# B, C and dt projected with the image tiles on two partition halves, with a new start and a new order of the queues

**Profile.** The page is one execution under the profiler, slowest core; times in us unless marked ns, Lnnn a source line. Parts: engine busy times, 40 slices in busy tenths (PEclk is TensorE's granted clock), DMA queues, the critical chain, the costliest instruction groups (busy, mean ns, idle before and its releaser), DMA issues.

```text
span 4274.7 us, 116348 instructions
## 1 busy us (share of the span) xinstructions
PE 3972.1 (93%) x44558; PEld 3394.3 (79%) x44558; DVE 3975.5 (93%) x7357; ACT 3319.1 (78%) x5252; POOL 3529.8 (83%) x2566
## 2 busy tenths in 40 slices
PE   0279999999999999999999999999999999999996
PEld 0268888888888888888888888888888888888886
DVE  8789999999999999999999999999999999999992
ACT  0068888888888888888888888888888888888884
POOL 0158898898889889888888988988898898889885
PEclk9989999999999999999999999999999999999998
DMA  9301111111111111111111111111111111111111
GB/s 393 136 20 39 39 39 40 38 39 46 39 38 39 39 39 39 45 40 37 41 39 39 39 44 35 41 42 38 39 39 41 36 41 44 39 39 39 40 29 34
DMA packets 115201, 213.40 MB, mean 50 GB/s; under 512 B 20064, under 2 KB 86496, under 8 KB 111584
## 3 DMA queue, kind: packets, MB, share of 16 engines
q1 hardware_dynamic: 114656, 205.97, 15.4%
HBM read 155.57 MB, written 50.33 MB: 48 GB/s over the span
## 4 chain that ended last, share of the span: by engine, by line
PE 67%; DVE 15%; issue 9%; POOL 4%; ACT 3%; DMA 1%; DVEq 0%; POOLq 0%; SPq 0%; ACTq 0%
PE shared L1118 18%; PE conv L1118 13%; PE shared L1157 10%; PE shared L1198 4%; PE shared L1208 4%; PE shared L1287 4%; PE ybank L1252 3%; PE ybank L1232 3%; PE shared L1265 3%; PE shared L1135 3%; DVE acc L839 2%; DVE yboth L787 2%; POOL S L448 2%; POOL R L405 2%; PE shared L1218 2%
## 5 line engine op out<-in xcount | busy, mean ns | idle before, releaser
L405 POOL TENSOR_TENSOR R<-dAs,cst 128x1024 fp32r<-128x1024 f32 x384 | 731.4, 1905 | 347.8 <-DVE sm L941 280.7
L839 DVE SCALAR_TENSOR_TENSOR acc<-conv,wcv,acc 128x504 f32<-128x504 f32 x1152 | 817.2, 727 | 51.3 <-ACT acc L608 27.2
L843 DVE SCALAR_TENSOR_TENSOR acc<-conv,wcv,acc 128x504 f32<-128x504 f32 x1152 | 817.0, 732 | 6.8
L474 POOL TENSOR_TENSOR yboth<-ya,yboth 128x512 f32<-128x512 f32 x384 | 496.1, 1292 | 79.8 <-ACT ya L547 79.4
L428 POOL TENSOR_TENSOR L<-L,G 128x512 f32<-128x512 f32 x384 | 493.7, 1292 | 3.2 <-ACT L L662 3.1
L967 DVE TENSOR_TENSOR yboth<-ybank,Xboth 64x512 f32<-64x512 f32 (+1 forms) x576 | 396.1, 688 | 103.3 <-PE ybank L1252 91.4
L481 POOL TENSOR_TENSOR ylo<-yboth,yhi 128x768 fp32r<-128x768 f32 x256 | 470.9, 1850 | 8.0 <-ACT yhi L556 8.0
L608 ACT ACTIVATE acc<-conv,bcv,wcv 128x512 f32<-128x512 f32 x384 | 297.2, 774 | 155.9 <-DVE acc L869 155.9
L1118 PE MATMUL conv<-xhi,win_lo 128*128 128x512 f32 x1152 | 369.7, 429 | 32.6 <-DVE acc_bc L843 13.4
L547 ACT ACTIVATE ya<-shared,bet,gam 128x512 f32<-128x512 f32 x384 | 299.2, 779 | 118.9 <-POOL yboth L474 78.3
L439 POOL TENSOR_TENSOR Xboth<-Xboth,dt 128x1024 f32<-128x1024 f32 x192 | 366.2, 1907 | 10.8 <-ACT Xboth L628 5.3
(11 more groups left out here) (131 smaller groups left out, 10634.6 us busy)
## 6 DMA issues: line engine op xcount, KB each, us to landing
xt<-in_x_channels_dram SPq DMA_DIRECT2D x64, 768.0 KB, 4.2
xres<-in_x_dram SPq DMA_DIRECT2D x512, 96.0 KB, 2.4
out_dram<-xres SPq DMA_DIRECT2D x512, 96.0 KB, 2.2
yboth<-in_x_channels_dram SPq DMA_DIRECT2D x8, 2048.0 KB, 9.8
acc<-in_x_channels_dram SPq DMA_DIRECT2D x8, 2048.0 KB, 9.7
Xboth<-in_x_channels_dram SPq DMA_DIRECT2D x8, 2048.0 KB, 9.7
yboth<-in_L_conv_W_in_dram SPq DMA_DIRECT2D x2, 790.0 KB, 9.1
Xboth<-in_W_out_dram SPq DMA_DIRECT2D x1, 1152.0 KB, 8.4
```

Source lines behind the costliest of these rows:

```text
L405: pool.tensor_tensor(R[:, :, :, :].rearrange("p s h l -> p (s h) l"), a, tri.unsqueeze(1).to_broadcast([128, 16, W]), ALU.mult).then_inc(s ...
L474: pool.tensor_tensor(yz[:, m], ya[:, :], yz[:, m], ALU.mult).then_inc(sem["yp"], 1)
L839: return dve.scalar_tensor_tensor(out=a[:, :, 1:W], in0=s3[:, :, 0:W - 1], scalar=weight(ky, 0), in1=a[:, :, 1:W], op0=ALU.mult, op1=ALU.add)
L843: return dve.scalar_tensor_tensor(out=a[:, :, 0:W - 1], in0=s3[:, :, 1:W], scalar=weight(ky, 2), in1=a[:, :, 0:W - 1], op0=ALU.mult, op1=A ...
```

**Timings so far.**

| what | before |
|---|---|
| median of three runs | 4277.09 us |
| the profiled execution, its own time | 4276.6 us |
| its span in the profile | 4274.7 us, mean granted clock 0.991 |
| PE busy | 3972.1 us (93%), 44558 instructions |
| PE weight loads busy | 3394.3 us (79%) |
| DVE busy | 3975.5 us (93%) |
| ACT busy | 3319.1 us (78%) |
| POOL busy | 3529.8 us (83%) |
| one tap of the convolution on DVE (128x504) | 727 to 732 ns |
| the same for B and C (48x504) | 723 to 728 ns |
| one table load on ACT | 1283 ns |

**Computes.**

```python
# x: (8, 64, 64, 384); H = W = 64; D_INNER = 768, NHEADS = 12, HEADDIM = 64, D_STATE = 16, chunk = 64 tokens
def _gn(v, G=32, eps=1e-5): ...            # group norm over image and group, no affine
zxbcdt = xf @ W_in                         # 384 -> 768 (z) + 768 (x) + 16 (B) + 16 (C) + 12 (dt)
dt = softplus(zxbcdt[..., D_INNER + CONV_DIM:] + dt_bias)
xBC = silu(conv3x3_depthwise(xBC, W_conv) + b_conv)      # over x, B and C channels, 'SAME'
y, _ = ssd_minimal_discrete(x_inner * dt[..., None], A[None, None, :] * dt, B_state, C_state, CHUNK)
y = y + x_inner * D_param
y = layer_norm(y) * gamma + beta
y = (y * silu(z)) @ W_out
out = x + layer0(_gn(x))
```

**Modification.** B, C and dt are projected as three more column groups of the convolution input (`project_halves`): the tokens of even image pairs go to partitions 0 to 47 (with dt between B and C), those of odd pairs to partitions 64 to 111, in 256 columns. The convolution of B and C, their SiLU and their accumulators then take 112 partitions by 256 instead of 48 by 512. dt is copied out of the bank (`take_dt`) and transposed to tokens by two transposes (`dt_tokens`).

At the start the weights are split by ScalarE and GpSimd behind the first two blocks of the input; W_out is loaded after the last block; the last block comes in four parts. Row 0 is normalised on VectorE in three pieces, and its taps write the accumulators directly, so nothing is cleared and three of six taps are left out in row 0. The last row leaves out the work for a row after it.

The orders of all five queues and of the shared banks are new. In ScalarE's order the functions change between SiLU and Exp six times in a step where they changed eight times. The functions shown here are called where the kernel's loop shows them; only PE's order is shown.

```diff
+HALF, TOKH = 64, TOK // 2
+BCR, DTR = HALF + BCP, HALF + DT0 + NH
+WBC = 2 * DI + HALF
+WIN = WBC + BCR
...
-        wbc = sb("wbc", [128, KC, NBC])
-        bctok = sb("bctok", [128, PR, 128])
...
+        xc_bc = sb("xc_bc", [BCR, TOKH])
+        bcC = [sb(f"bcC{n}", [BCR, TOKH]) for n in range(2)]
+        dtv = sb("dtv", [DTR, TOKH])
...
+        wst = [v[:, 0:2 * DI] for v in (xt[:, :, :].rearrange("p k n -> p (k n)"), spare[1], xt[:, :, :].rearrange("p k n -> p (k n)"))]
+        wtail = ya[:, 0:KC * (W_in.shape[1] - 2 * DI)].rearrange("p (k n) -> p k n", k=KC)
+        wost = yboth[:, 0:MT * C].rearrange("p (m n) -> p m n", n=C)
+        tails = [(0, NS, WBC + B0), (NS, 2 * NS, WBC + C0), (2 * NS, 2 * NS + NH, WBC + DT0)]
...
-            for k in range(2):
-                sp.dma_start(wst[k], W_in[128 * k:128 * k + 128, :]).then_inc(s_wst[k], 16)
-            sp.dma_start(wost, W_out.rearrange("(m p) n -> p m n", p=128)).then_inc(s_wout, 16)
...
+                parts = TAIL if n == NBLOCK - 1 else 1
...
+            for n in range(NBLOCK):
                 if n == 2:
-                    sp.wait_ge(s_wsplit, 2)
-                    sp.dma_start(wst[2], W_in[256:384, :]).then_inc(s_wst[2], 16)
-                    sp.wait_ge(s_wosplit, 2)
-                if n == 3:
+                    for k in range(2):
+                        sp.dma_start(wst[k], W_in[128 * k:128 * k + 128, 0:2 * DI]).then_inc(s_wst[k], 16)
+                    sp.dma_start(wtail, W_in[:, 2 * DI:].rearrange("(k p) n -> p k n", p=128)).then_inc(s_wtail, 16)
...
+            sp.wait_ge(s_stat, B * (NBLOCK - 2))
+            sp.dma_start(wost, W_out.rearrange("(m p) n -> p m n", p=128)).then_inc(s_wout, 16)
...
+            for k in range(KC):
+                pool.wait_ge(s_whi, k + 1)
+                pool.tensor_tensor(win_lo[:, k, 0:2 * DI], wst[k], win_hi[:, k, 0:2 * DI].bitcast(F32), ALU.subtract).then_inc(s_wsplit, 1)
...
+            act.wait_ge(s_init, 4)
+            for k in range(KC):
+                act.wait_ge(s_wst[k], 16)
+                act.activation(win_hi[:, k, 0:2 * DI], wst[k], ACT.Copy).then_inc(s_whi, 1)
+            act.wait_ge(s_wtail, 16)
+            for a, b, at in tails:
+                act.activation(win_hi[:, :, at:at + b - a], wtail[:, :, a:b], ACT.Copy).then_inc(s_whi, 1)
...
-            def take_bc(t):
+            def take_dt(t):
 
                 if not t.exists():
                     return
-                wait(act, "dtT_mm", t, 1)
-                wait(act, "cv_mm", t.back(1), 1)
-                src = bank_of("dtT", 0, t)[:, 0:PR * NBC].rearrange("p (a n) -> p a n", a=PR)[:, :, 0:2 * NS]
-                act.activation(bctok[:, :, 0:64].rearrange("p a (s n) -> p a s n", s=2)[:, :, :, 0:NS],
-                               src.rearrange("p a (s n) -> p a s n", s=2), ACT.Copy).then_inc(sem["bct"], 1)
+                wait(act, "cv_mm", t, 1)
+                wait(act, "dtT_mm", t, 0)
+                act.activation(dtv[:, :], conv_bank(t, BC)[0:DTR, 0:TOKH], ACT.Copy).then_inc(sem["dtv"], 1)
...
-                act.activation(bcC, xc_bc[C0:C0 + NS, :], ACT.Silu).then_inc(sem["bc_act"], 1)
+                for n, at in enumerate((0, HALF)):
+                    last = act.activation(bcC[n][at:at + NS, :], xc_bc[at + C0:at + C0 + NS, :], ACT.Silu)
+                last.then_inc(sem["bc_act"], 1)
...
-            for k in range(KC):
...
-                    dve.tensor_copy(wout_hi[:, :, :], wost).then_inc(s_wosplit, 1)
...
-                    dve.tensor_copy(win_hi[:, k, at:at + b - a], wst[k][:, a:b]).then_inc(s_wsplit, 1)
...
-            dve.memset(acc[:, 1], 0.0).then_inc(s_init, 1)
-            dve.memset(acc_bc[:, 1], 0.0).then_inc(s_init, 1)
...
-                ins = dve.tensor_scalar(acc[:, 0, m], acc[:, 1, m], bcv[:, m:m + 1], None, ALU.add)
...
+            x0 = [xt[:, k].rearrange("p (b w) -> p b w", w=W) for k in range(KC)]
+            for k in range(KC):
+                s = gn_s[:, k].unsqueeze(2).to_broadcast([128, B, W])
+                dve.tensor_tensor(x0[k], x0[k], s, ALU.mult).then_inc(s_x0scaled, 1)
+            for k in range(KC):
+                dve.wait_ge(s_x0scaled, k + 1)
+                s = gn_t[:, k].unsqueeze(2).to_broadcast([128, B, W])
+                last = dve.tensor_tensor(x0[k], x0[k], s, ALU.add)
+                if k < KC - 1:
+                    last.then_inc(s_x0, 1)
+            last.then_inc(sem["xn"], 2)
...
+                if t.first() and k < 6:
+                    if k == 1:
+                        wait(dve, "cv_mm", t, o + 1)
+                        dve.tensor_scalar(this, src, weight(1, 1), bias, ALU.mult, ALU.add).then_inc(sem["tap"], 2)
+                    elif k == 3:
+                        wait(dve, "tap", t, 6 * o + 2)
+                        left(a3, 1).then_inc(sem["tap"], 2)
+                    elif k == 5:
+                        wait(dve, "tap", t, 6 * o + 4)
+                        right(a3, 1).then_inc(sem["tap"], 2)
+                    return
+                if t.last() and k >= 6:
+                    return
...
+            def project_halves(dst, par):
+
+                n = 0
+                for wt, xv in ((win_lo, xhi), (win_hi, xlo), (win_hi, xhi)):
+                    for k in range(KC):
+                        pairs = xv[:, par, k].rearrange("p (a f n) -> p f a n", f=2, n=128)
+                        for f in range(2):
+                            col = WBC - HALF * f
+                            last = pe.matmul(dst, wt[:, k, col:col + BCR], pairs[:, f], start=(n == 0), stop=(n == 6 * KC - 1))
+                            n += 1
+                return last
...
-                        tok = slice(128 * p + 64 * i, 128 * p + 64 * i + 64)
-                        pe.matmul(bank[64 * i:64 * i + 64, 64 * p:64 * p + 64], bcB[:, tok], bcC[:, tok], start=True, stop=True)
-                for p in range(PR):
-                    at = 256 + BCP * p
-                    last = pe.transpose(bank[:, at:at + BCP], xc_bc[:, 128 * p:128 * p + 128], cst[0:BCP, IDENT:IDENT + BCP])
+                        tok = slice(128 * (p // 2) + 64 * i, 128 * (p // 2) + 64 * i + 64)
+                        pe.matmul(bank[64 * i:64 * i + 64, 64 * p:64 * p + 64], xc_bc[:, tok], bcC[p % 2][:, tok], start=True, stop=True)
+                for a in range(PR // 2):
+                    at = 256 + 128 * a
+                    last = pe.transpose(bank[:, at:at + BCR], xc_bc[:, 128 * a:128 * a + 128], cst[0:BCR, IDENT:IDENT + BCR])
...
-            def bc_channels(t):
-
+            def dt_tokens(t):
                 if not t.exists():
                     return
-                wait(pe, "bct", t, 1)
-                wait(pe, "tapb", t, -2)
-                for p in range(PR):
-                    last = pe.transpose(conv_bank(t, BC)[:, 128 * p:128 * p + 128], bctok[:, p], ident)
-                last.then_inc(sem["cv_mm"], 1)
-
-            def bc_dt_tokens(t):
-
-                if not t.exists():
-                    return
                 bank = wait_free(pe, t, "dtT", 0)
-                wait(pe, "xn", t, 2)
-                for p in range(PR):
-                    for k in range(KC):
-                        last = pe.matmul(bank[:, NBC * p:NBC * p + NBC], xt[:, k, 128 * p:128 * p + 128], wbc[:, k], start=(k == 0), stop=(k == KC - 1))
+                wait(pe, "dtv", t, 1)
+                settle(pe)
+                for a in range(PR // 2):
+                    last = pe.transpose(bank[:, 128 * a:128 * a + DTR], dtv[:, 128 * a:128 * a + 128], cst[0:DTR, IDENT:IDENT + DTR])
...
             for j, k, n, t, r, q, o in steps():
                 y_transposed(q, 0)
+                b_and_c(r)
+                y_transposed(q, 1)
                 conv_input(t, 1)
-                y_transposed(q, 1)
+                decay_matrix(r, 1)
+                c_channels(r, 0)
                 y_transposed(q, 2)
-                c_channels(r, 0)
-                x_tokens(r, 0)
+                y_transposed(q, 3)
                 conv_input(t, 2)
                 scan_state(q, 2)
+                y_from_state(r, 0)
+                y_transposed(q, 4)
+                x_tokens(r, 0)
+                y_transposed(q, 5)
                 x_tokens(r, 1)
-                y_transposed(q, 3)
-                y_transposed(q, 4)
-                y_from_state(r, 0)
-                c_channels(r, 1)
-                decay_matrix(r, 2)
+                z_tile(r, 0)
+                conv_input(t, 3)
+                z_tile(r, 1)
+                out_pair(q, 0)
+                out_pair(q, 1)
                 y_in_row(r, 0, 0)
                 y_in_row(r, 0, 1)
-                y_transposed(q, 5)
-                conv_input(t, 3)
+                conv_input(t, 4)
+                decay_matrix(r, 2)
+                conv_input(t, 5)
                 x_tokens(r, 2)
-                conv_input(t, 4)
+                c_channels(r, 1)
+                x_tokens(r, 3)
```

(155 more changed lines are left out.)

307 lines of the change are left out of this document (145 added, 162 removed), and 18 rows, old and new, of the table FILLS.

**Forecast.** The prediction took TensorE to bound the middle of the run. It summed 50 us for the rows, 24 for the start, 12 for the first row and 3 for the drain to 89 us, so 4188 us, likely range 4140 to 4235.

**Outcome.** The kernel now needs 1.6% less time.

The changed kernel takes 4207.25 us (median of four runs, 4205.84 to 4208.12) where the kernel before takes 4276.89 us beside it; the ratio is 0.9835, with a 95% interval of 0.9818 to 0.9852. That is 69.6 us less. The profiled execution has a span of 4206.3 us. The kernel before was run again beside each group of experiments and took 4277.75, 4279.60 and 4277.34 us there; the changed kernel was not, so differences from its 4207.25 us are good to 1 to 3 us.

What follows compares the result with a forecast made beforehand.

Steps and rivals of the forecast that it cites:

- PE's own work per row: In each row, TensorE loses 3.5 us of small products and transposes and gains 18 products and two transposes: 0.6 us less likely.
- the pace of a product: On TensorE: 0.284 us for 512 columns and 0.202 for 384, giving an estimate of 0.12 to 0.17 us for 256.
- That PE's work sets the row: In the middle of the run, only TensorE's work and its 0.94 us of idle time per row count.
- That PE's idle time would close by 0.2 us per row: In the rows, more slack on VectorE and ScalarE closes part of TensorE's idle time, perhaps 0.2 us per row.
- The start: Before the first convolution product: earlier statistics and a shorter chain bring the first tile's product some 24 us earlier.
- the statistics would follow the DMA: At the start, with weights split on ScalarE and GpSimd, the statistics end near 133 us where they ended at 147.2.
- the clearing of the accumulators: Between statistics and first product: 8 us of clearing leave the chain.
- Row 0: In the first image row, three taps of six suffice, about 2 us per tile on the fill chain: 12 us.
- the drain: At the end of the run, the drain gives about 3 us.
- The danger named: All queues' new order fits the chip worse: PE idles 1.5 us more per row, 96 us, near 4335 us; chance of slower 0.04.

**Why the prediction was right in size and partly wrong in its reasons.**

The change made the kernel 69.6 us faster (4276.89 to 4207.25 us), and 4188 us had been forecast, with a range of 4140 to 4235. The main cause is in the rows, not in the start: with the whole start put back as it was (weights, last block, row 0) the changed kernel took 4226.8 us, so the start is worth 19.6 us, and the other 50 us belong to the new work of the rows and the new order. Of these, 33.5 us are 60 rows that take 61.93 us in the mean instead of 62.49. The remaining 16 to 17 us lie in the filling and draining of the pipeline. The filling goes with the order: in the kernel before with nothing but the new order, the first residual addition of row 0 came at 310.3 us instead of 334.5. How the gain of a row divides between the new work and the new order no run shows: with the old work the new order made the rows longer, and the new work was not tried in the old order.

**PE's own work per row.** The forecast said 0.1 to 1.0 us less, 0.6 likely. PE's busy time fell by 37.9 us over the whole run, but only by 25.2 us in the 58 rows of the middle (3568.2 to 3543.0), 0.43 us per row. That is within the range, and the parts were off: the pace of a product had been taken from busy times of groups, 0.284 us for 512 columns and 0.202 for 384, but instructions overlap and such sums count twice. On the chain nine products of 512 columns take 2.09 us, 0.232 each, and the 18 new ones of 256 columns 2.12 us (at 248.64 us, where the chain goes through them), 0.118 each, just under the estimate of 0.12 to 0.17. They replace 2.61 us of small products and 0.44 us of transposes.

**That PE's work sets the row.** The forecast counted only PE's work and its idle time in a row. This step failed for the kernel after. Before the change it was true of the group in question: with a third of the old products left out the kernel before took 4222.3 us instead of 4279.6, 57 us for 0.87 us in each row. After the change it is not: with six of the 18 new products left out the kernel took 4207.09 us, no change. PE is busy for 985.15 of 1000 us all the same. What sets a row now is a loop that leaves PE behind the z tiles (2041 us in the trace), goes over GpSimd (3.41 us for one instruction, 0.62, 1.24, 1.28), PE, VectorE and ScalarE's four normalising instructions (3.79 us), and returns to PE at 2062 us; the new products run beside it. With those four instructions cut to 512 of 768 channels, and PE's work untouched, the kernel took 4166.27 us, 41 us less. The z tiles are on this loop too: with three products (0.70 us) left out of one of them, the rows in which no collision came took 61.27 us instead of 61.90. So the mechanism of the shorter row is: the change took 3 us of PE's work off the loop that set the row, and another loop sets it now, which is only 0.5 us shorter. The new loop leaves little to gain behind it: in the kernel with the shorter normalising, a row whose chain stays on PE takes 61.02 us. The Trainium skill, Perfetto Trace Analysis, section "Identifying the Most-Contended Engine", says that the busy share of matmuls is no good measure of how close TensorE is to its roofline. The trace agrees that it is a poor guide, with 98.5% busy and nothing gained by less work.

**That PE's idle time would close by 0.2 us per row.** It went from 56.8 to 51.1 us in 58 rows, 0.1 us per row, half of the forecast. VectorE's and ScalarE's room (VectorE 957.70 to 902.64 us in 1000, six table loads per row instead of eight) did not become time, because the loop contains only part of their work. Part of what was won went to a collision. GpSimd's instruction R takes 3.41 us where the same one takes 1.91 elsewhere, while VectorE forms the low part of the data:

```profile
2043.25 1.75 DVE L1067 TENSOR_TENSOR xlo<-xt,xhi 128x1536 fp32r<-128x1536 f32 x1
...
2043.35 3.41 POOL L430 TENSOR_TENSOR R<-dAs,cst 128x1024 fp32r<-128x1024 f32 x1 [2.36 <-DVE dAs L992]
```

That is 1.5 us on GpSimd in each row, on the loop. What all of it is worth was not tried; with the shorter normalising, rows in which R took 2.89 us instead of 3.41 were 0.29 us shorter. Together, the rows gave 33.5 us instead of the 50 forecast.

**The start.** The forecast had the statistics end at 133 us and the first tile's product 24 us earlier (its own terms add up to 22.5). They ended at 143.9, and the product came 11.5 us earlier. The step that failed is that the statistics would follow the DMA. They began at 8.79 us instead of 25, but VectorE itself needs 24 times 4.84 us, waited 16.6 us for blocks in its first 50 us (the weights were loaded behind the second block), and from 49 us on ran with hardly a gap; the last block in four parts took 6.26 us instead of 4.84. With the weights put back first, the kernel took 4213.8 us, 6.5 us more. From the end of the statistics to the first product the gain was 8.2 us (27.9 to 19.7), as large as forecast, but by luck: 8 us of it had been put on the clearing of the accumulators, which was not on the chain before (156.90 to 164.88 us, while GpSimd normalised row 0 and PE formed the token products). What went was the group for B, C and dt, from 162.37 to 175.09 us before, in which PE also waited 5.85 us for the low part of row 0; after, the new group takes from 158.66 to 163.62 us.

**Row 0.** Three taps fewer in each of seven tiles were put at 12 us. With six taps and cleared accumulators the kernel took 4221.55 us, 14.3 us more. In that trace the clearing stood in the way of the first product, which came 6.2 us later. That leaves some 8 us for the taps, an estimate, as they were not tried by themselves; 12 had been put on them. Together the start was overrated, 36 us against 19.6.

**What was left out.** The total came out near by luck: rows and start were 33 us too large in the sum, and a fill that the new order shortens (16 to 17 us with the drain, which had been put at 3) was not in it. The danger named, that the new order fits the chip worse, did not come; but it is real. The same order with the old work took 4754.5 us, and the new kernel with three products fewer in one z tile took 4282.4 us.

**What to carry to other kernels.**

Before pricing a piece of work by an engine's busy share, follow the chain through one period of the loop and see whether the piece is on it: here 0.87 us per row was worth 57 us on the loop, and six products beside it were worth nothing on an engine that is 98.5% busy. An order of queues that has been fitted to one set of durations is fitted to these alone, so removing work needs a new look at what then runs at the same time. Take the pace of an engine from start times on the timeline, not from the busy sums of overlapping groups.

**What the runs showed of the hardware that was not expected.**

**Less work, more time.** Leaving three products out of one z tile, 0.70 us of PE's work per row, made 50 of 60 rows 1.5 us longer (63.43 against 61.90 us) and the other 10 rows 0.6 us shorter (61.27 us). In the 50, three small casts of VectorE took 2.04 us instead of 0.33 and ended with GpSimd's R, which began with them (2077.02 and 2077.05 us) and took its usual 1.91 us. In the 10, the casts were over, VectorE began the low part of the data 0.03 us ahead of R, and R took 3.48 us. So one kernel has two lengths of a row, and which engine comes first decides. In two other kernels (the new order with the old work, and the one with three products fewer and the low part formed earlier) the low part (128x1536, both inputs in SBUF) took 3465 and 2994 ns in the mean instead of 1751. The Trainium skill, SBUF — State Buffer, section "Who interferes with whom", says that VectorE instructions with two SBUF inputs, or in a two-port mode such as casts may enter, contend with GpSimd, and that whoever issues first keeps the shared ports for the whole instruction. The rows agree with it: R, held at 2043.35 us, ends 1.76 us after the low part does, near its own 1.91.

**The clock.** In the run of the new order with the old work PE was busy for 93% of the middle, and its granted clock there was 0.95 in the mean, where it is 1.00 after the change. In steps of 5 us (PE, weight loads, DVE, ACT, POOL, then granted clock):

```profile
2085.00:2090.00 5.00, 4.41 (x118) 3.65 (x116) 4.93 (x10) 4.97 (x11) 3.06 (x2) 1.00 0.01 3
2090.00:2095.00 5.00, 3.31 (x26) 2.54 (x29) 3.23 (x7) 1.11 (x4) 2.20 (x2) 0.76 0.41 122
2095.00:2100.00 5.00, 5.00 (x104) 4.55 (x100) 2.39 (x4) 0.97 (x3) 4.68 (x4) 0.50 0.35 118
2100.00:2105.00 5.00, 5.00 (x62) 3.78 (x57) 4.90 (x11) 2.94 (x6) 0.42 (x2) 0.72 0.01 3
```

PE was idle for 1.7 us in the second row, and the clock was at half (1.2 instead of 2.4 GHz) for the whole of the third, although PE was busy throughout it, before it rose again in the fourth. So a wait on PE costs more than itself: of the 8 us by which this kernel's row is longer than that of the kernel before (70.44 against 62.46 us), some is the slower clock. How much was not measured.
